# A vision tower's attention on one Trainium2 core: the scores of the first pass in result tiles of 32 rows, three rotating PSUM banks, and the values moved to the head of the next position

**Profile.** How to read it: one execution, slowest core, us unless ns; L and a number is a source line. 1 busy time by engine, 2 the same in 40 slices (tenths; PEclk the granted TensorE clock), 3 DMA queues, 4 the chain that set the end, 5 groups by cost and what they waited for, 6 DMA issues and landing times. The chain is left out here.

```text
span 3250.9 us, 84628 instructions
## 1 busy us (share of the span) xinstructions
PE 2989.0 (92%) x32827; PEld 2268.6 (70%) x32827; DVE 2332.7 (72%) x5616; ACT 1637.8 (50%) x3331; POOL 1873.5 (58%) x2093
## 2 busy tenths in 40 slices
PE   6999998399999999999999947799999899999998
PEld 6877777288877887888888712466666666666665
DVE  5888887578888888888888557776333377777775
ACT  5677676156666666566666535444444322222221
POOL 2545555256666666666666534556677156666666
PEclk9999999589999999999999969899999999999999
DMA  5776776736666556666655346333665344777432
GB/s 164 217 216 208 216 218 182 178 94 164 165 163 164 147 149 159 154 163 168 162 147 148 96 157 196 83 79 97 165 177 166 96 81 71 113 111 114 78 53 37
DMA packets 594619, 464.66 MB, mean 143 GB/s; under 512 B 289385, under 2 KB 571549, under 8 KB 593780
## 3 DMA queue, kind: packets, MB, share of 16 engines
q1 hardware_dynamic: 549528, 430.82, 50.9%
q0 software_dynamic: 44736, 29.00, 5.2%
HBM read 230.00 MB, written 212.77 MB: 136 GB/s over the span
## 5 line engine op out<-in xcount | busy, mean ns | idle before, releaser
L2013 POOL DMA_INDIRECT out<-ex_y,ex_rows x248 | 413.5, 1667 | 295.7 <-DVE ex_y L2116 239.3
L871 DVE TENSOR_REDUCE p_mx<-p_psS 98x2 f32<-98x390 f32 (+1 forms) x1024 | 526.8, 556 | 0.0
L817 ACT ACTIVATE p_after<-p_psF 98x392 f32<-98x392 f32 x512 | 255.2, 498 | 480.5 <-PE p_psF L963 469.3
L820 ACT ACTIVATE p_probs<-p_psE 98x392 f32<-98x392 f32 x1024 | 450.1, 496 | 0.0
L865 DVE COPY_PREDICATED p_psS<-p_later,p_psD 98x196 f32<-98x196 uint32 x1024 | 330.4, 361 | 119.4 <-PE p_psS L949 110.9
L766 POOL TENSOR_SCALAR_AFFINE_SELECT p_after<-p_after 98x392 f32<-98x392 f32 x512 | 274.7, 536 | 242.8 <-ACT p_after L817 242.7
L770 POOL TENSOR_SCALAR_AFFINE_SELECT p_probs<-p_probs 98x392 f32<-98x392 f32 x512 | 274.7, 536 | 85.4 <-ACT p_probs L820 80.0
L986 PE MATMUL p_psO<-p_probs,p_v 98*32 98x196 f32 x4096 | 279.7, 345 | 2.1 <-POOL p_probs L770 1.9
L1530 ACT ACTIVATE sh_g<-sh_psG,sh_first_b 128x512 f32<-128x512 f32 (+1 forms) x200 | 135.8, 679 | 285.2 <-PE sh_psG L104 274.5
L1506 POOL DMA_INDIRECT scratch_xe<-sh_xs,sh_sidx x196 | 203.1, 1036 | 74.1 <-issue 53.9
L104 PE MATMUL sh_psG<-sh_xT,sh_first_w1h 128*128 128x512 bf16 (+1 forms) x800 | 234.7, 376 | 10.9 <-DMA sh_blk<-in_blk 10.9
(11 more groups left out here) (293 smaller groups left out, 9171.6 us busy)
## 6 DMA issues: line engine op xcount, KB each, us to landing
scratch_stack<-p_st SPq DMA_DIRECT2D x64, 784.0 KB
p_L<-scratch_stack SPq DMA_DIRECT2D x192, 196.0 KB, 4.4
p_U<-scratch_stack SPq DMA_DIRECT2D x192, 196.0 KB, 4.6
scratch_xe<-p_zero SPq DMA_DIRECT2D x32, 1152.0 KB, 6.2
p_x<-in_x SPq DMA_DIRECT2D x16, 1344.0 KB, 10.8
p_x<-in_x SPq DMA_DIRECT2D x16, 1008.0 KB, 9.1
p_K<-scratch_stack SPq DMA_DIRECT2D x64, 196.0 KB, 4.2
p_vraw<-scratch_v SPq DMA_DIRECT2D x32, 392.0 KB
```

The costliest lines, as they stand in the source:

```text
L817: act.activation(after[c][:].rearrange("p h t -> p (h t)"), psF[:, 0:4 * TILE], ACT.Exp, scale=DK ** -0.5).then_inc(p_ok.sem, 1)
L820: act.activation(probs[c][:, b, :], psE[:, b, 0:PAIR], ACT.Exp, scale=DK ** -0.5).then_inc(p_ok.sem, 1)
L871: nc.vector.tensor_reduce(mx[g1][:, c, 4 * q1 + 2 * b:4 * q1 + 2 * b + 2], own, AX.X, ALU.max).then_inc(s_max.sem, 1)
L2013: nc.gpsimd.indirect_dma_start(out=d["out"], out_offset=bass.IndirectOffsetOnAxis(ap=rows[w][0:height, at:at + 1], axis=0), in_=y[u][0:hei ...
```

**Timings so far.**

| what | value |
|---|---|
| median of 3 runs | 3253.4 us |
| span of the profiled execution | 3250.9 us |
| TensorE matmul (PE) | 2989.0 us, 92% |
| TensorE weight load (PEld) | 2268.6 us, 70% |
| VectorE (DVE) | 2332.7 us, 72% |
| ScalarE (ACT) | 1637.8 us, 50% |
| GpSimd (POOL) | 1873.5 us, 58% |

**Computes.**

```python
def _rel_shift(x):
    B, H, S, L = x.shape
    x = jnp.pad(x, ((0, 0), (0, 0), (0, 0), (1, 0)))
    x = x.reshape(B, H, L + 1, S)
    return x[:, :, 1:S + 1, :]
...
    term1 = jnp.einsum('bhqd,bhkd->bhqk', Q, K)
    term2 = jnp.einsum('bhqd,kd->bhqk', Q, r)
    term3 = jnp.einsum('hd,bhkd->bhk', u, K)[:, :, None, :]
    term4 = jnp.einsum('hd,kd->hk', v, r)[None, :, None, :]
    scores = (term1 + term3 + _rel_shift(term2 + term4)) / jnp.sqrt(dk)
    attn = jax.nn.softmax(scores, axis=-1)
    out = jnp.einsum('bhqk,bhkd->bqhd', attn, V).reshape(B, S, H * dv)
```

**Patch.** The first pass makes each head's scores in eight matmuls instead of two or three. The 98 rows of a half are cut into quarters of 32, 32, 32 and 2 rows. A quarter gets its keys up to the end of its own 32-wide square from L, placed so that the square of every quarter lies in the same columns (`OWN` to `OWN + 31`), and its later keys from U at the left of the strip. Two heads share a bank, and three banks rotate over the pairs of heads; psD and the matmul that filled one of its columns go. VectorE's copy takes 31 columns for each head instead of 98, within the bank, and the maximum runs over 195 or 196 columns as before. The columns that no matmul writes are set once. In each position TensorE takes the values first, and they are those of the quad before, same half. ScalarE copies the values' result (`ot`) at the head of the second half instead of at the end of the first.

```diff
+QUARTER = 32
+QUARTERS = [(32 * t, min(QUARTER, TILE - 32 * t)) for t in range(4)]
+OWN = S - 1 - QUARTER + QUARTER - 1
+STRIP = OWN + QUARTER + 1
...
-        outside = sb("outside", [TILE, 4], BF16)
-        later = sb("later", [TILE, TILE], U32)
+        later = [sb(f"later{c}", [TILE, QUARTER - 1], U32) for c in range(2)]
...
-        psS, psD = pb("psS", [TILE, 2, 512]), pb("psD", [TILE, 512])
+        psS = [pb(f"psS{x}", [TILE, 512]) for x in range(3)]
...
-        s_ok, chosen, s_max = signal("s_in_psum", 6), signal("s_selected", 4), signal("row_max", 4)
+        s_ok, chosen, s_max = signal("s_in_psum", 4), signal("s_selected", 4), signal("row_max", 4)
...
+        def unit(s, c, b):
+
+            return (s * 2 + c) * 2 + b
+
+        def strips(bank):
+
+            return bank[:, 0:2 * STRIP].rearrange("p (h t) -> p h t", h=2)
...
                     s, k, n, q, g, u = where(i, r)
+                    if c == 1 and known(s, 1, SLOTS + 1):
+                        _, k0, _, q0, g0, _ = where(i, r - 1)
+                        act.wait_ge(pv_ok.sem, pv_ok.at(s - 1))
+                        act.wait_ge(ott_ok.sem, ott_ok.at(k0 - 2))
+                        act.activation(ot[g0][:, q0, :], psO[:, 0:S], ACT.Copy).then_inc(ot_ok.sem, 1)
                     if known(s, 0, SLOTS):
                         act.wait_ge(pv_ok.sem, pv_ok.at(s - 1, c + 1))
                         act.wait_ge(e_ok.sem, e_ok.at(s, 3 * c + 1))
                         for b in range(2):
                             act.wait_ge(e_ok.sem, e_ok.at(s, 3 * c + b + 2))
                             act.activation(probs[c][:, b, :], psE[:, b, 0:PAIR], ACT.Exp, scale=DK ** -0.5).then_inc(p_ok.sem, 1)
-                    if c == 0 and known(s, 1, SLOTS + 1):
-                        _, k0, _, q0, g0, _ = where(i, r - 1)
-                        act.wait_ge(pv_ok.sem, pv_ok.at(s - 1))
-                        act.wait_ge(ott_ok.sem, ott_ok.at(k0 - 2))
-                        act.activation(ot[g0][:, q0, :], psO[:, 0:S], ACT.Copy).then_inc(ot_ok.sem, 1)
                     if c == 1 and q == 2 and known(k, -1, IMAGES - 1):
                         g1 = (g + 1) % 2
                         act.wait_ge(mch.sem, mch.at(k + 1))
                         nc.vector.memset(dst[STACK:CORNER, :, column:PAIR:S], value).then_inc(corners, 1)
                 dve.wait_ge(masks_in, 16 * 2)
                 nc.vector.tensor_copy(ident16[:], ident[0:TILE, 0:TILE]).then_inc(made, 1)
-                nc.vector.memset(outside[:], NEVER).then_inc(made, 1)
-                nc.vector.tensor_scalar(later[:], never32[:, 0:TILE], 0.0, None, ALU.is_lt).then_inc(made, 1)
-                dve.wait_ge(made, 3)
+                for bank in psS:
+                    nc.vector.memset(bank[:], NEVER).then_inc(made, 1)
+                last_rows = slice(QUARTERS[3][0], TILE)
+                for c in range(2):
+                    for at, tall in QUARTERS[0:3]:
+                        nc.vector.tensor_scalar(later[c][at:at + tall, :], never32[at:at + tall, at + 1:at + QUARTER], 0.0, None,
+                                                ALU.is_lt).then_inc(made, 1)
+                    nc.vector.memset(later[c][last_rows, :], 1 - c).then_inc(made, 1)
+                dve.wait_ge(made, 12)
+                for c in range(2):
+                    spot = slice(QUARTER - 2, QUARTER - 1) if c else slice(0, 1)
+                    nc.vector.tensor_scalar(later[c][last_rows, spot], never32[last_rows, TILE - 1:TILE], 0.0, None,
+                                            ALU.is_lt).then_inc(made, 1)
+                dve.wait_ge(made, 14)
 
                 def position(i, r, c):
                     s, k, n, q, g, u = where(i, r)
                         if q1 == 0 and c == 0:
                             dve.wait_ge(mch.sem, mch.at(k1 - 2))
                         for b in range(2):
-                            own = psS[:, b, 0:PAIR].rearrange("p (h t) -> p h t", h=2)
-                            upper = psD[:, 2 * TILE * b:2 * TILE * (b + 1)].rearrange("p (h t) -> p h t", h=2)
-                            dve.wait_ge(s_ok.sem, s_ok.at(s1, 3 * c + b + 2))
-                            nc.vector.copy_predicated(own[:, :, c * TILE:(c + 1) * TILE],
-                                                      later[:].unsqueeze(1).broadcast_to([TILE, 2, TILE]),
-                                                      upper).then_inc(chosen.sem, 1)
+                            own = strips(psS[unit(s1, c, b) % 3])
+                            dve.wait_ge(s_ok.sem, s_ok.at(s1, 2 * c + b + 1))
+                            nc.vector.copy_predicated(own[:, :, OWN + 1:OWN + QUARTER],
+                                                      later[c][:].unsqueeze(1).broadcast_to([TILE, 2, QUARTER - 1]),
+                                                      own[:, :, 0:QUARTER - 1]).then_inc(chosen.sem, 1)
                         for b in range(2):
-                            own = psS[:, b, 0:PAIR].rearrange("p (h t) -> p h t", h=2)[:, :, 0:S - 1 + c]
+                            own = strips(psS[unit(s1, c, b) % 3])[:, :, QUARTER - 1:STRIP - 1 + c]
                             dve.wait_ge(chosen.sem, chosen.at(s1, 2 * c + b + 1))
                             nc.vector.tensor_reduce(mx[g1][:, c, 4 * q1 + 2 * b:4 * q1 + 2 * b + 2], own,
                                                     AX.X, ALU.max).then_inc(s_max.sem, 1)
             def _(pe):
                 for s in (s_ok, e_ok, pv_ok, mtr, ott_ok, at_ok, wo_ok):
                     s.open(pe)
-                pe.wait_ge(made, 3)
+                pe.wait_ge(made, 14)
                 pe.wait_ge(keys_in[0], 16 * 3)
 
                 def stage_s(s, q, g, u, c, n):
                         pe.wait_ge(stacks[q // 2].sems[u], stacks[q // 2].at(n, u))
                     if isinstance(s, int) and s == 2 * QUADS and c == 0:
                         pe.wait_ge(keys_in[1], 16 * 3)
-                    mid, first, second = slice(g * S + c * TILE, g * S + (c + 1) * TILE), g * S, g * S + TILE
-                    pe.wait_ge(chosen.sem, chosen.at(s, 2) if c else chosen.at(s - 1))
-                    wide = TILE - c
-                    for j in range(4):
-                        h = 4 * q + j
-                        last = nc.tensor.matmul(psD[:, j * TILE:j * TILE + wide], U[u][0:STACK, h][:, mid],
-                                                K[u][0:STACK, h][:, mid.start + 1:mid.start + 1 + wide], start=True, stop=True)
-                    if c == 1:
-                        last = nc.tensor.matmul(psD[:, 0:4 * TILE].rearrange("p (h t) -> p h t", h=4)[:, :, TILE - 1], ident16[:], outside[:],
-                                                start=True, stop=True)
-                    last.then_inc(s_ok.sem, 1)
+                    first = g * S
                     for b in range(2):
-                        pe.wait_ge(s_max.sem, s_max.at(s, b + 1) if c else s_max.at(s - 1, b + 3))
+                        before = unit(s, c, b) - 3
+                        pe.wait_ge(s_max.sem, s_max.at(before // 4, before % 4 + 1))
+                        bank = psS[unit(s, c, b) % 3]
                         for j in range(2):
-                            h = 4 * q + 2 * b + j
+                            h, left = 4 * q + 2 * b + j, STRIP * j
                             low, up, key = L[u][0:STACK, h], U[u][0:STACK, h], K[u][0:STACK, h]
-                            out = psS[:, b, j * S:(j + 1) * S]
-                            if c == 0:
-                                nc.tensor.matmul(out[:, 0:TILE], low[:, mid], key[:, first:second], start=True, stop=True)
-                                last = nc.tensor.matmul(out[:, TILE:S - 1], up[:, mid], key[:, second + 1:second + TILE], start=True, stop=True)
-                            else:
-                                last = nc.tensor.matmul(out, low[:, mid], key[:, first:first + S], start=True, stop=True)
+                            for at, tall in QUARTERS:
+                                row = c * TILE + at
+                                cut, end = slice(first + row, first + row + tall), left + OWN + QUARTER
+                                count = S if c and tall < QUARTER else row + QUARTER
+                                last = nc.tensor.matmul(bank[at:at + tall, end - count:end], low[:, cut], key[:, first:first + count],
+                                                        start=True, stop=True)
+                            for at, tall in QUARTERS:
+                                row = c * TILE + at
+                                cut = slice(first + row, first + row + tall)
+                                if c and tall < QUARTER:
+                                    last = nc.tensor.matmul(bank[at:at + tall, left + STRIP - 1:left + STRIP], low[:, cut],
+                                                            key[:, first:first + 1], start=True, stop=True)
```

(9 more changed lines are left out.)

**Effect.** The edit cost 1.0% of the run time.

The changed kernel takes 3287.28 us (median of 4 runs, 3275.91 to 3295.92), the kernel before 3254.28 us beside it: a ratio of 1.0104, 95% interval 1.0084 to 1.0123, so 1% slower. The profiled execution spans 3274.2 us, where that of before spans 3250.9.

The account below looks back on a forecast made before the run. TensorE, busy 1175.85 of 1195 us, was taken to set attention's pace. From 3253 us, 51 for the first pass and 15 for the rows' wait came off and 3 for setup went on: 3190 us, range 3140 to 3300.

Parts of the forecast that it names:

- The pass shrinks by 0.10 us a position, 51 us in all: First pass in attention: tiles side by side cut 0.57 to 0.44 us, 0.03 given back for more matmuls; 512 positions.
- The wait for the maximum's rows gets a value stage in front and should mostly go: Second pass's wait, 2.0 us in 100 us: a value stage of over 0.36 us ahead saves about 15 us.
- TensorE can't take short pairs of weight load and matmul that fast: First pass, way to slower: 32 pairs at 0.03 us need 0.96 us, +200 us, about 3440 us; chance of slower 0.22.
- VectorE's shorter copy: VectorE's copy goes from 2x98 to 2x31 elements a row; with a sixth of the stretch idle, no gain counted.
- The third bank: Bank rotation in the first pass: its slack was held to be off the path, with no gain counted.
- The 3 us forecast for the setup: Before the first matmul: eleven more small VectorE operations add about 3 us.

**Why the prediction was wrong.**

The forecast was 3190 us, faster, by 51 us from a shorter first pass (the scores for the row maximum) and 15 from a shorter wait of the second pass for the maximum's rows. Measured: 3287.3 us against 3254.3, ratio 1.0104 (1.0084 to 1.0123).

**The main cause.** The new first pass does make an undisturbed image 0.83 us shorter, but TensorE then outruns two supplies, the small transfers that bring the maximum's rows and, as the traces are read here, its own instructions, and what it waits for them, with the spells at half clock that follow such waits, costs more. Per pair of images 0.82 us is won in one image and 1.87 us lost in the other. In attention the wait for the maximum's rows went from 17.1 to 38.1 us, pauses put down to its own instructions from 0 to 28.9 us, a wait for the loads of the operands L, U and K from almost none to 7.2 us, and the spells at a granted clock of 0.50 from one (6.8 us) to 18 (95.6 us, at most 44 us of work lost beyond before). That relieving one is not enough was shown by runs: with eight of SyncE's loads per pair of images left out the kernel took 3277.6 us, the rows' wait was 3.6 us and the pauses had grown to 53.4 us; with the 2-row matmuls left out it took 3260.6 us, the pauses were 6.7 us and the rows' wait had grown to 49.2 us. With both left out it took 3204.0 us, with 2.3 us of wait for the rows, 6 spells (27.3 us) and still 27.8 us of pauses. The kernel before, with most of the data of those loads cut, took 3229.3 us. So the changed first pass is the faster once the rows' wait and most of the spells are gone; a run without the pauses was not made, and the two cuts of the loads are not the same, so by how much stays open.

**"The pass shrinks by 0.10 us a position, 51 us in all": the size was right, where nothing else is in the way.** 0.83 us over 8 positions is 0.104 us. Of this 0.09 us is the pass itself: in quiet images, those between an even image's copy of the maxima and the odd one's, it takes 0.54 us on average, before 0.62 (the forecast took 0.57 from one position). The forecast had no term for the hand-overs between matmuls with 32 columns of weights and with 98; in the new order there are no more of them than before. With the tiles in the old order, in which six of eight positions have two more, the quiet image had a median of 18.60 us (before 18.47, after 17.64) and the kernel took 3314.6 us.

**"The wait for the maximum's rows gets a value stage in front and should mostly go": wrong, and the step that failed first.** It went from 17.1 to 38.1 us. With the new order alone, on the kernel before, that wait was 16.2 us and the time 3257.3 us, ratio 1.0014 (0.9996 to 1.0031): VectorE's copy of the maxima came later after their transpose (1.19 us, before 0.81), and the lead was gone. In the whole changed kernel TensorE reaches the wait 5.2 us after the copy, before 5.1, so the lead was gone there too, and the last row lands 7.1 us after the copy began, before 5.8. For SyncE issues 20 transfers between the even image's maxima and the odd image's, done 16 to 17 us after the former, with the full data or with less; an image of 18.5 us left 2.6 us of room, one of 17.7 leaves 0.7. A faster TensorE makes this wait longer. With eight of the 20 transfers left out it fell to 3.6 us.

**"TensorE can't take short pairs of weight load and matmul that fast", 0.96 us a pass as the way to slower: not as priced.** It took 32 pairs in 0.54 us. What the traces point to is the supply of instructions over a longer time. The 16 KB packets in the profile's instruction queue (q8), 650 to 1800 us, rose from 150 to 225, one for 253 and for 255 matmuls and weight loads, with pauses of 28.9 us where there were none; without the 2-row matmuls there were 200 packets and 6.7 us of pauses. The pauses all fall in the images between an odd copy and the next, most of them (22.4 of 28.8 us) within 12 us of the issue of a store of 1152 KB of zeros, and 3 to 5 us after that issue a fetch starts in one case of 30; what that store adds was not tested. The prediction priced a burst and not the supply, so its way to slower was a loss of 200 us, and it had no term for one of 30.

**The clock had no term.** The sum took every microsecond at the granted clock of the stretch before (0.98: 0.50 for the first 29.1 us and for one spell of 6.8, the rest 1.00). Images in which the clock fell to 0.50 for 3.4 or 6.8 us took 21.95 us from the odd copy of the maxima to the next (18 of 30), the others 19.79 (12 of 30). Part of those 2.2 us is the longer wait ahead of the spell; how much each bears was not separated.

**VectorE's shorter copy was off the path, as said:** 361 to 226 ns each, and no wait of TensorE had named it. The third bank was not tried by itself. The 3 us forecast for the setup came true: VectorE's first operations for the masks and banks take 3.5 us, before 0.3.

**What to carry to other kernels.**

When an engine sets the pace, write down for each of its feeders how much room it has per period (here 2.6 us for SyncE's chain, and the 7.7 us that a 16 KB packet of instructions lasted, 5.1 after the change) before counting a gain over all periods. Two feeders that are near their limits can hide each other, so relieving either alone may show little (here 3277.6 and 3260.6 us, with both edits 3204.0); take both away in one run. Look at where in the period the waits fall as well: here all pauses lay in one image of two, near one large store. When small tiles are to pay, put work of the same tile shape next to each other (a passing cost about 0.1 us here), count the instructions, and look for idle time put down to issue.

**What the runs showed of the hardware that was not expected.**

- The profile's instruction queue moved 16 KB packets, 225 in 1150 us after and 150 before. In each of the ten traces there was one for 251 to 255 matmuls and weight loads. All 18 pauses over 0.6 us ended 1.2 to 1.7 us after one had landed. Cutting seven eighths of the data of half of the loads did not shorten the pauses (36.7 us).
- A store of 1152 KB went with a gap in those fetches in each of the ten traces: for the 28 to 32 stores of a trace between 650 and 1800 us, 0 to 2 of them started 3 to 5 us after the issue (5 with the tiles in the old order), where the mean rate would give 8 to 12. With the eight loads left out, 51.9 of 55.3 us of pauses from the first copy of the maxima to the last came within 12 us of such a store. Whether the pauses would go with the store stays open.
- In the changed kernel idle times of 1.4 to 2.9 us on TensorE were followed by 3.4 or 6.8 us at a granted clock of 0.50, yet waits of 1.64 and 1.70 us passed without one, so such a wait has a price that varies from one to the next.
- Passing between 32-wide and full-width matmuls cost about 0.1 us: 0.28 us from the values' second part to a full-width matmul, 0.16 us to a 32-wide one; 0.22 us from full-width transposes to a full-width matmul, 0.32 us to a 32-wide one.
- Four tiny transfers per image, issued by ScalarE in place of SyncE, were enough to make TensorE wait 54.7 us for exponentials and to take the kernel to 3342.7 us.
